# Turning the next group ahead of the present group's products in the first stage

**Profiler page.** The page is one execution under the profiler, slowest core; times in us unless marked ns, Lnnn a source line. Parts: engine busy times, 40 slices in busy tenths (PEclk is TensorE's granted clock), DMA queues, the critical chain, the costliest instruction groups (busy, mean ns, idle before and its releaser), DMA issues. The chain is left out here.

```text
span 2867.6 us, 51041 instructions
## 1 busy us (share of the span) xinstructions
PE 2457.3 (86%) x17672; PEld 1141.7 (40%) x17672; DVE 2037.7 (71%) x3794; ACT 1438.4 (50%) x1819; POOL 318.0 (11%) x652
## 2 busy tenths in 40 slices
PE   4604578879999949999999999999999999995787
PEld 3503466646666612332332332323323233323666
DVE  6477323356565549998998998989989899943554
ACT  4501134333333212666666666666666666673443
POOL 2410034531222220000000000000000000002000
PEclk9756798889999966999999999999999999998999
DMA  3343655400212131001010101010101001000000
GB/s 127 118 118 89 187 152 145 118 16 4 70 37 74 37 99 48 24 23 32 16 31 17 30 16 31 16 31 16 31 17 31 22 25 31 16 5 6 15 22 22
DMA packets 128119, 140.97 MB, mean 49 GB/s; under 512 B 27504, under 2 KB 103664, under 8 KB 127216
## 3 DMA queue, kind: packets, MB, share of 16 engines
q1 hardware_dynamic: 127856, 137.56, 17.0%
HBM read 82.56 MB, written 54.53 MB: 48 GB/s over the span
## 5 line engine op out<-in xcount | busy, mean ns | idle before, releaser
L1443 DVE TENSOR_REDUCE e_mx<-e_psM 128x1 f32<-128x512 f32 x2048 | 1315.7, 686 | 136.3 <-PE e_psM L1555 129.1
L1530 ACT ACTIVATE e_Pt<-e_psS 128x1024 f32<-128x1024 f32 x1024 | 992.2, 1021 | 533.5 <-PE e_psS L1564 530.4
L1555 PE MATMUL e_psM<-e_XS,e_QS 96*128 96x512 bf16 x2048 | 725.2, 394 | 30.6 <-DMA e_XS<-xp 20.3
L1564 PE MATMUL e_psS<-e_QS,e_XS 128*128 128x512 bf16 x2048 | 611.1, 380 | 17.2 <-issue 15.5
L1575 PE MATMUL e_psO<-e_Pt,e_Vh 128*32 128x512 f32 x4096 | 549.8, 609 | 0.7 <-ACT e_Pt L1530 0.7
L1555 PEld LDWEIGHTS e_psM<-e_XS,e_QS 96*128 96x128 bf16 x2048 | 197.7, 97 | 671.3 <-DVE e_mx L1443 474.1
L1564 PEld LDWEIGHTS e_psS<-e_QS,e_XS 128*128 128x128 bf16 x2048 | 197.8, 99 | 219.5 <-ACT e_Pt L1530 28.3
L1505 POOL TENSOR_TENSOR e_M<-e_mneg,e_one 128x16 bf16<-128x16 f32 x32 | 7.1, 223 | 1453.1 <-DVE e_mneg L1448 1453.1
L1207 ACT ACTIVATE m_sg<-m_psG 128x512 f32<-128x512 f32 x64 | 38.2, 597 | 258.4 <-PE m_psG L1263 258.4
L1575 PEld LDWEIGHTS e_psO<-e_Pt,e_Vh 128*32 128x32 f32 x4096 | 80.8, 108 | 215.7 <-issue 214.1
L1068 DVE SCALAR_TENSOR_TENSOR X<-m_psY,m_wt,X 128x256 f32<-128x256 f32 x256 | 106.0, 476 | 47.0 <-PE m_psY L1271 47.0
(11 more groups left out here) (233 smaller groups left out, 2307.6 us busy)
## 6 DMA issues: line engine op xcount, KB each, us to landing
e_QS<-qp SPq DMA_DIRECT2D x192, 64.0 KB, 2.5
e_XS<-xp SPq DMA_DIRECT2D x192, 64.0 KB, 2.5
kv<-a_vs SPq DMA_DIRECT2D x8, 1024.0 KB, 5.5
d_kn<-kv SPq DMA_DIRECT2D x32, 256.0 KB, 3.0
d_kg<-kv SPq DMA_DIRECT2D x64, 128.0 KB, 2.8
d_tbd<-tn SPq DMA_DIRECT2D x128, 64.0 KB, 2.2
vx<-m_vst SPq DMA_DIRECT2D x8, 1024.0 KB, 6.3
e_Vh<-vx SPq DMA_DIRECT2D x32, 256.0 KB, 2.7
```

The lines of the kernel that those rows point to most:

```text
L1443: v.reduce_max(mx[r % 2][:, t, q:q + 1], psM[place(t * NQC + q) % MB][:], AX.X).then_inc(max_used, 1)
L1530: a.activation(Pt[kt % 2][:, half * 2 * QC:(half + 1) * 2 * QC], psS[half][:].rearrange("p a c -> p (a c)"), ACT.Exp, scale=float(d) ** -0 ...
L1555: t_.matmul(psM[at % MB][:], QS[r % RING][0:KR, t * P:(t + 1) * P], XS[r % RING][0:KR, q * QC:(q + 1) * QC], start=True, stop=True).then_i ...
L1564: last = t_.matmul(psS[half][:, q], XS[r % RING][:, kt * P:(kt + 1) * P], QS[r % RING][:, q0:q0 + QC], start=True, stop=True)
```

**Timings so far.**

| what | before |
| --- | --- |
| time, median of three runs (lowest to highest) | 2877.37 us (2873.51 to 2880.83) |
| the profiled execution: its own time, its span | 2869.79 us, 2867.6 us |
| busy share of the span: PE, DVE, ACT, POOL | 86%, 71%, 50%, 11% |
| first stage: first values product starts, last key product ends | 28.65 us, 135.65 us |
| first read of the next stage is issued | 142.56 us |
| one group, 58.05 to 70.40 us: busy PE, DVE, ACT, POOL | 9.27, 8.79, 8.01, 6.10 us |
| one group's transposes; values; key products with the gap in them | 1.1 to 2.0; 5.1 to 6.4; 3.4 to 5.3 us |
| one group's mask; eviction of products; of values; tanh (ACT) | 2.19; 2.27; 1.02; 2.06 us |

**Reference program.**

```python
def layer0_attention(x, W, ...):              # x is layer-normed, 2 x 2048 tokens, 256 wide
    x_act = jnp.tanh(x)
    static_out = jnp.einsum('bld,ed->ble', x_act, W)
    q = k = to_heads(x_act)                   # 16 heads of 16
    v = to_heads(static_out)
    # per head, token by token:
    #   S = lam * S;  u = beta * (v_t - S^T k_t);  S = S + k_t u^T;  o_t = S^T q_t
    ...
```

**Patch.** TensorE transposes group g+1 before it does the values and key products of group g. VectorE masks the products of group g-1, then copies group g+1, and works out statistics for group g+3 where it did so for g+2. ScalarE evicts the products of group g-1 after the mask of group g, and applies tanh to group g+2 after it has evicted the values of group g. GpSimd and SP are as before.

```diff
--- before.py
+++ after.py
@@ -206,12 +206,18 @@
             constants()
             moments(1)
             dve.wait_ge(powers, 1)
+            keep_turned(0)
+            norms(0)
+            moments(2)
             for g in range(NG):
-                keep_turned(g)
-                norms(g)
-                if g + 2 < NG:
-                    moments(g + 2)
-                keep_products(g)
+                if g >= 1:
+                    keep_products(g - 1)
+                if g + 1 < NG:
+                    keep_turned(g + 1)
+                    norms(g + 1)
+                if g + 3 < NG:
+                    moments(g + 3)
+            keep_products(NG - 1)
 
         @block.gpsimd
         def _(pool):
@@ -279,28 +285,37 @@
             a.activation(s_t[:, 0:1], s_in[:, 0:1], ACT.Exp, scale=-1.0).then_inc(expz, 1)
             keys(0)
             square(0)
+            keys(1)
+            square(1)
             for g in range(NG):
                 mask(g)
-                if g + 1 < NG:
-                    keys(g + 1)
+                if g >= 1:
+                    earlier(g - 1)
                 values(g)
-                if g + 1 < NG:
-                    square(g + 1)
-                earlier(g)
+                if g + 2 < NG:
+                    keys(g + 2)
+                    square(g + 2)
+            earlier(NG - 1)
 
         @block.tensor
         def _(pe):
             t_ = nc.tensor
             pe.wait_ge(w_loaded, 32)
-            for g in range(NG):
-                par = g % 2
+
+            def turn(g):
                 pe.wait_ge(tanh_done, (g + 1) * GT)
                 if g >= 1:
                     pe.wait_ge(turned_kept, g)
                 for k in range(KC):
                     for j in range(GT):
-                        last = t_.transpose(psT[:, k, j * P:(j + 1) * P], xa[:, par, j, k * P:(k + 1) * P], ident[:])
+                        last = t_.transpose(psT[:, k, j * P:(j + 1) * P], xa[:, g % 2, j, k * P:(k + 1) * P], ident[:])
                 last.then_inc(turned, 1)
+
+            turn(0)
+            for g in range(NG):
+                par = g % 2
+                if g + 1 < NG:
+                    turn(g + 1)
                 pe.wait_ge(turned_kept, g + 1)
                 if g >= 1:
                     pe.wait_ge(v_kept, g)
```

**Predicted.** The prediction took a loop between TensorE and VectorE, with no engine full, to bound the first stage. Waits of 15.0 us less a 2.6 us later start give 12.4; 2877.4 less 12.4 is 2865 us, between 2858 and 2873.

**After the run.** Change in run time: -0.53%.

| what | before | after |
| --- | --- | --- |
| time, median of seven runs each (lowest to highest) | 2874.04 us (2868.37 to 2880.83) | 2861.22 us (2850.81 to 2863.25) |
| the profiled execution: its span | 2867.6 us | 2859.8 us |
| first values product starts | 28.65 us | 31.38 us |
| last key product ends | 135.65 us | 119.62 us |
| first read of the next stage is issued | 142.56 us | 126.56 us |

The ratio of after to before is 0.9947, with a 95% interval of 0.9929 to 0.9964. Times 2874, that is a gain of 10.3 to 20.4 us. The interval is too wide to say whether the later stages lost or gained a few us.

A forecast was written before the change was run, and what follows sets the result against it.

The forecast's parts named there:

- The start: First stage: first values product, behind the second group's tanh and transposes, starts near 31.2 us instead of 28.65, a loss of 2.6.
- values (5.2 to 5.6): First stage, each group: TensorE's values product takes 5.2 to 5.6 us, back to back with transposes and key products.
- 11.8 was forecast: First stage: transposes, values and key products with their gap run back to back, near 11.8 us a group instead of 13.8.
- key products with their gap (about 4.9): First stage, each group: TensorE's key products and the idle gap inside them together take about 4.9 us.
- The rival that the prediction named: Key products: 11.9 us of unexplained gaps absorb all 15.0 saved, leaving the late start, 2880 us; no separate chance given.

**Why the prediction came out as it did.**

**The main cause, as forecast.** The kernel is faster because TensorE no longer waits for a copy, which takes away 15.0 us of waits and, by a higher granted clock, most of 10.5 us of its values products (the multiplication by the weight, sixteen matmul records a group); longer idle gaps in its key products (256 small matmul records a group) take part of that back. The prediction said that TensorE stands still about 2.1 us a group for a copy that VectorE makes only after it has masked the products, and that the change hides that copy behind a values product. The seven waits, 15.0 us, are gone, and the first stage ends 16.0 us earlier (135.65 to 119.62 us). With the wait alone put back into six groups of the changed kernel the stage ends 15.6 us later again. With only VectorE's copy moved ahead, and TensorE's order as before, 5.8 us of the 16.0 appear: the copy then still has nothing to hide behind.

**The number.** The forecast was 12.4 us and 2865 us; the medians differ by 12.8 us, at 2861.22 us. The sum is close partly by luck, because terms that it left out nearly cancel. TensorE's part of the stage, from its first values product (before) or the transposes ahead of it (after); "gaps" is idle time inside the key products for which the profile shows no releaser, and the overlap, where the records of neighbouring matmuls overlap, is what remains:

| us | before | after |
| --- | --- | --- |
| waits for the copy | 15.0 | 0 |
| values products | 44.4 | 33.9 |
| gaps and waits in the key products | 14.2 | 20.1 |
| key products | 23.7 | 25.7 |
| transposes of the last seven groups | 10.8 | 12.6 |
| overlap of neighbours | -1.1 | -2.3 |
| sum | 107.0 | 90.0 |
| starts at | 28.65 | 29.61 |

The values products give 10.5 us that were not forecast, and the overlap 1.2; the gaps and waits take 5.9, the key products 2.0 and the transposes 1.8. The start lost 1.0 instead of 2.6. Together that is 3.6 us, by which the stage's 16.0 us exceed the forecast 12.4.

**The step that failed: "values (5.2 to 5.6)".** The prediction kept the length of the values product. It fell from 44.4 to 33.9 us for the eight, and a group took 11.0 us on average from the second to the last where 11.8 was forecast (13.8 before). In the seven products behind the first TensorE's granted clock was 0.61 to 0.72 before and 0.65 to 1.00 after, and length times clock stays at 3.6 to 3.7 us. The first product shows a clock of 1.00 in both and fell from 6.35 to 4.60 us, which stays unexplained. With the wait back in six groups the clock was 0.56 to 0.72 and those six products took 34.8 instead of 25.6 us. With the wait of the kernel before kept but filled with idle matmuls, the seven products behind a filling ran at a clock of 1.00 and took 3.6 to 3.7 us each. So a wait of about 2 us ahead of a product cost not only itself but about 1.5 us more in the product (9.2 us over six), and these clocks were within reach in the trace of the kernel before. The wait is not the only pause that counts: with it cut to 1.4 us, by VectorE's copy moved ahead alone, five of seven products took 3.72 us, and two took 6.4 at a clock of 0.57 and 0.58, close behind a gap in the key products of 2.2 to 2.3 us. The Trainium skill, page "TensorE: Matmul & The Clock Gate", section "Part 1: The HAM clock gate (the "warmup" mystery)", says that half clock is the default and that activity releases it; these runs agree.

**The step that failed: "key products with their gap (about 4.9)".** TensorE's idle time inside the key products was taken as constant. It grew from 14.2 us in eight gaps to 19.8 us in nine, and the clock fell behind some of them (0.50 from 61 to 64 us, behind a gap of 2.8), where the transposes and key products, in all 1.8 and 2.0 us longer, ran slower. The rival that the prediction named, that what TensorE lacks in the gaps is supplied during the waits, is right in direction: with the waits put back into six groups the gaps were 13.8 us. But it takes back 5.6 us of the 15.0, not all. The gaps are not a collision with the stores: with each group's 1 MB store of keys and values moved behind its key products, in all groups but the last, the DMA engines were 0.00 to 0.08 busy inside nine of ten gaps, and the gaps still summed to 19.2 us. They lie at multiples of about 127 matmul records, each with its weight load, which is about one packet of the instruction queue (16.5 KB), and key products use one up in 1.5 to 2.0 us. With 12 matmul records added to each of seven groups the gaps moved with the count. That the engine waits there for its next instructions is inferred from this; no run changed how fast they arrive, or how many the key products have. The Trainium skill, page "Runtime: NRT & Kernel Launch", section "Instruction fetch mechanics", says that instructions are refilled in blocks of 256 (16 KiB), at a cost that is mostly hidden. The block agrees with the trace. If the gaps are that cost, it is hidden only in part here: of about 17 packet ends in the changed stage nine have a gap, of 1.7 to 3.1 us, all inside the small matmuls.

**The start.** The first values product was forecast near 31.2 us and came at 31.38. But the loss of 2.6 us was counted whole: the transposes ahead of it are those that used to stand ahead of the second group's product, so the stage's work begins only 1.0 us later (29.61 against 28.65).

**The whole kernel.** The later stages' code is unchanged, and the interval of the ratio (0.9929 to 0.9964, a gain of 10.3 to 20.4 us) holds the stage's 16.0.

**What to carry to other kernels.**

A wait of TensorE for an eviction should be priced with the clock of the matmuls behind it: read the granted clock of those stretches and compare their length with one at full clock. To hide an eviction, move the producer ahead by one step so that other matmuls stand between, as swapping the evicting engine's order alone left the eviction's own length here (1.4 us for a copy of 1.2). Gaps without a releaser that sit at fixed instruction counts can grow when waits are removed from around them, here from 14.2 to 19.8 us.

**What the runs showed of the hardware.**

- Six float32 matmuls of constants a group in TensorE's wait made the stage 6.4 us shorter, because the values products behind them ran at a granted clock of 1.00 instead of 0.61 to 0.72.
- The same kernel lost about 22 us in a later stage of unchanged code (1513.1 against 1490.8 us), with 33 gaps of no shown releaser ahead of its score matmuls instead of eight (22.0 against 2.8 us). Adding TensorE instructions early can cost time far behind.
- Idle gaps of TensorE between small matmuls lay at multiples of about 127 matmul records in all six kernels, and moved with the count when matmuls were added ahead of them. A 1 MB store inside them, with a DMA share of 0.62 to 1.01 in eight of nine gaps, did not lengthen them: 19.8 us with it, 19.2 us with the store moved behind the small matmuls in all groups but the last.
